# Eight weight pieces of a first fill, each loaded in two transfers with three in flight

### Which function is being tuned?

```python
x = x + tanh(g_xattn[0]) * L0_xattn(layernorm(x), ctx, Wq, Wk, Wv, Wo)     # 64x64 weights, windows of 16
x = x + tanh(g_ffn[0])   * L0_ffn(layernorm(x), gate, kernel, lora_A, lora_B, lora_A_shared, lora_B_shared)
x = x + tanh(g_xattn[1]) * L1_xattn(layernorm(x), ctx, ctx, mask, wq, wk, wv, wo)
x = x + tanh(g_ffn[1])   * L1_ffn(layernorm(x), router_w, A, B)

# L0_ffn: x @ kernel + bias + LoRA, with A_eff = sum_n gate[n] * lora_A[n], B_eff likewise
# L1_xattn: 32 query heads of 128, 8 key heads; wq and wo are 512x4096 and 4096x512, wk and wv 512x1024
```

### What was edited?

Each of the eight pieces of the first fill is loaded in two transfers, of two of its four steps, and each transfer has its own semaphore. Counted through all sixteen, a transfer waits for the landing of the one three places ahead; before, a piece waited for the piece two places ahead. The readers wait for both semaphores of a piece. The later fifteen pieces are still one transfer each. The order of the queue and the bytes are as they were.

```diff
--- before.py
+++ after.py
@@ -37,7 +37,8 @@
 SPAN = 2 * STRETCH
 PER_TURN = P // SPAN
 HALVES = 2
-APART = 2
+SHARES = 2
+AHEAD = 3
 GATED = 4
 OUTSIDE = -1e30
 SLOTS = BLOCKS // HALVES
@@ -241,7 +242,7 @@
             "score1", "lim1", "low1", "exp1", "rec1", "norm1", "pt1", "pt1_ev", "pv1", "oT_act", "oT_dve", "out1", "x3",
             "averager", "router_sum", "averaged", "centered", "t3", "t3_ev",
             "mid", "chain", "shifted", "expd", "weighed", "wT", "wT_ev", "delta", "x4", "g4", "stored")}
-        w_in = [al.sem(f"w{n}_in") for n in range(len(USES))]
+        w_in = [[al.sem(f"w{n}_{k}_in") for k in range(SHARES if n < RING else 1)] for n in range(len(USES))]
         block = ctx.enter_context(nc.Block())
 
         def piece(*use):
@@ -258,10 +259,14 @@
                            "kernel": ("ffn", HALVES - 1), "q": ("q1", i), "o": ("out1", i)}[kind]
             return s[name], value + 1
 
+        def await_piece(engine, *use):
+            for landed in w_in[PLACE[use]]:
+                engine.wait_ge(landed, 16)
+
         def split_high(act, *use, halves=range(2)):
 
             n = NTH[use]
-            act.wait_ge(w_in[PLACE[use]], 16)
+            await_piece(act, *use)
             if n >= PARTS:
                 act.wait_ge(*used(SPLIT[n - PARTS]))
             for half in halves:
@@ -325,11 +330,15 @@
                             sp.wait_ge(*low_made(before, half))
                     else:
                         sp.wait_ge(*used(before))
-                if APART <= n < RING:
-                    sp.wait_ge(w_in[n - APART], 16)
                 if n == GATED:
                     sp.wait_ge(s["pv0"], 1)
-                sp.dma_start(ring[:, n % RING], a["weights"][n]).then_inc(w_in[n], 16)
+                shares = len(w_in[n])
+                for k in range(shares):
+                    other = n * SHARES + k - AHEAD
+                    if other >= 0 and n < RING:
+                        sp.wait_ge(w_in[other // SHARES][other % SHARES], 16)
+                    steps = slice(k * KT // shares, (k + 1) * KT // shares)
+                    sp.dma_start(ring[:, n % RING, steps], a["weights"][n][:, steps]).then_inc(w_in[n][k], 16)
 
             def load_experts():
 
@@ -604,7 +613,7 @@
             def mix(total, done, use, c):
 
                 if c == 0:
-                    dve.wait_ge(w_in[PLACE[use]], 16)
+                    await_piece(dve, *use)
                     dve.tensor_scalar(total, piece(*use)[:, c], gcol[:, c:c + 1], None, ALU.mult).then_inc(s[done], 1)
                 else:
                     dve.wait_ge(s[done], c)
@@ -955,7 +964,7 @@
 
                 w = piece(*use)
                 if steps[0] == 0:
-                    pe.wait_ge(w_in[PLACE[use]], 16)
+                    await_piece(pe, *use)
                     pe.wait_ge(s["ctxT_in"], 16)
                 for k in steps:
                     last = pe.matmul(bank[:], ctxT[:, k], w[:, k], start=(k == 0), stop=(k == KT - 1))
@@ -1013,7 +1022,7 @@
             turn_rows(t1_ps, s["t1"])
             pe.wait_ge(s["kraw"], KV_CHUNKS)
             turn_k(0)
-            pe.wait_ge(w_in[PLACE["kernel", 0]], 16)
+            await_piece(pe, "kernel", 0)
             kern = piece("kernel", 0)
             halves = [slice(half * D // HALVES, (half + 1) * D // HALVES) for half in range(HALVES)]
 
@@ -1052,7 +1061,7 @@
             def project_q(g):
                 if g < PLAIN:
                     pe.wait_ge(s["xT"], 1)
-                    pe.wait_ge(w_in[PLACE["q", g]], 16)
+                    await_piece(pe, "q", g)
                     for k in range(KT):
                         last = pe.matmul(q_ps[g % 2][:], xnT[:, k], piece("q", g)[:, k], start=(k == 0), stop=(k == KT - 1))
                     last.then_inc(s["q1"], 1)
@@ -1134,7 +1143,7 @@
                 if heads[0] == 0:
                     for engine in range(2):
                         pe.wait_ge(*o_kept(g, engine))
-                    pe.wait_ge(w_in[PLACE["o", g]], 16)
+                    await_piece(pe, "o", g)
                     if g == 0:
                         pe.wait_ge(s["v1_ev"], KV_CHUNKS)
                 for h in heads:
```

### What does the profiler show before the change?

The page is one execution under the profiler, slowest core; times in us unless marked ns, Lnnn a source line. Parts: engine busy times, 40 slices in busy tenths (PEclk is TensorE's granted clock), DMA queues, the critical chain, the costliest instruction groups (busy, mean ns, idle before and its releaser), DMA issues.

```text
span 137.3 us, 2506 instructions; the slowest of 8 cores (132.8 to 137.3 us)
## 1 busy us (share of the span) xinstructions
PE 124.4 (91%) x941; PEld 81.5 (59%) x941; DVE 89.8 (65%) x183; ACT 65.6 (48%) x162; POOL 32.5 (24%) x43
## 2 busy tenths in 40 slices
PE   4899999689859997999999989999999998999882
PEld 4869984564348553445576537566474576667840
DVE  0464889645998054057756985594655977989752
ACT  3386417300500034516849772936639459692120
POOL 5100053830792002054005210502205022000010
PEclk9999999986985699999999999999999999999997
DMA  4589998389868999999999988959800000000002
GB/s 123 139 253 284 298 281 311 100 274 191 174 258 253 234 365 270 321 329 341 324 346 327 327 317 272 246 167 286 279 14 0 0 0 5 2 2 0 0 0 76
DMA packets 6235, 26.75 MB, mean 195 GB/s; under 512 B 1520, under 2 KB 2672, under 8 KB 3280
## 3 DMA queue, kind: packets, MB, share of 16 engines
q1 hardware_dynamic: 5792, 26.10, 61.6%
q10 hardware_dynamic: 432, 0.50, 1.3%
HBM read 26.34 MB, written 0.26 MB: 194 GB/s over the span
## 4 chain that ended last, share of the span: by engine, by line
PE 65%; ACT 12%; DVE 9%; issue 7%; DMA 4%; DVEq 0%; SPq 0%; ACTq 0%
PE products L949 15%; PE products L961 9%; PE products L900 5%; PE products L1141 5%; PE products L1057 5%; ACT S L477 5%; PE products L1022 4%; DMA ctx_rows<-in_ctx 4%; PE products L1071 3%; PE products L927 2%; ACT wh L269 2%; ACT qx L463 2%; DVE wl L281 2%; DVE qx L720 2%; PE products L856 1%
## 5 line engine op out<-in xcount | busy, mean ns | idle before, releaser
L584 POOL TENSOR_TENSOR qx<-qx,tables 128x256 f32<-128x256 f32 x16 | 14.8, 945 | 46.5 <-ACT qx L463 46.5
L281 DVE TENSOR_TENSOR wl<-ring,wh 128x1024 fp32r<-128x1024 f32 x20 | 23.5, 1216 | 0.0
L269 ACT ACTIVATE wh<-ring 128x1024 fp32r<-128x1024 f32 x20 | 20.7, 1052 | 0.0
L961 PE MATMUL products<-ring,ctxT 128*128 128x512 f32 x32 | 17.2, 649 | 0.0
L1141 PE MATMUL products<-ring,vT 128*128 128x512 f32 x32 | 15.0, 605 | 0.0
L477 ACT ACTIVATE S<-S,smax 128x64 f32<-128x64 f32 x32 | 10.7, 346 | 1.1 <-DVE smax L731 1.1
L143 POOL TENSOR_TENSOR norm_rstd<-norm_moments,norm_power 128x1 f32<-128x1 f32 x4 | 2.7, 674 | 34.7 <-DVE norm_moments L135 34.7
L1141 PEld LDWEIGHTS products<-ring,vT 128*128 128x128 f32 x32 | 5.7, 189 | 6.6 <-issue 6.6
L711 DVE TENSOR_TENSOR qx<-qx,tables 128x512 f32<-128x512 f32 x8 | 7.0, 874 | 3.4 <-ACT qx L463 3.3
L727 DVE SCALAR_TENSOR_TENSOR S<-products,cap 128x256 f32<-128x256 f32 x8 | 3.4, 422 | 8.2 <-PE products L1084 8.2
L484 ACT ACTIVATE S<-products 128x256 f32<-128x256 f32 x8 | 3.0, 380 | 11.5 <-PE products L1093 11.5
(11 more groups left out here) (152 smaller groups left out, 238.3 us busy)
## 6 DMA issues: line engine op xcount, KB each, us to landing
ring<-in_weights SPq DMA_DIRECT2D x23, 1024.0 KB, 10.6
x<-in_x SPq DMA_DIRECT2D x1, 256.0 KB, 3.1
ctx_rows<-in_ctx SPq DMA_DIRECT2D x1, 256.0 KB, 5.2
ctxT<-in_ctxT SPq DMA_DIRECT2D x1, 256.0 KB, 7.0
tables<-in_tables SPq DMA_DIRECT2D x1, 256.0 KB, 10.6
PT<-in_B_shared SPq DMA_DIRECT2D x1, 256.0 KB, 8.6
small<-in_small ACTq DMA_DIRECT2D x1, 228.0 KB, 5.4
small<-in_small ACTq DMA_DIRECT2D x1, 136.0 KB, 3.3
```

The costliest lines, as they stand in the source:

```text
L269: act.activation(parts(use)[0][:, steps], piece(*use)[:, steps], ACT.Copy).then_inc(s["w_hi"], 1)
L281: eng.tensor_tensor(low[:, steps], piece(*use)[:, steps], high[:, steps].bitcast(F32), ALU.subtract)\
L584: pool.tensor_tensor(qsin[:, g % 2, :, here], qraw[:, g % 2, :, there], half_table(sinq, half), ALU.mult)\
L961: last = pe.matmul(bank[:], ctxT[:, k], w[:, k], start=(k == 0), stop=(k == KT - 1))
```

### What were the times without the change?

| what | value |
|---|---|
| time, median of 3 runs | 140.37 us (139.35 to 142.04) |
| time of the profiled execution | 139.63 us |
| its span, slowest core (core 6) | 137.3 us; the 8 cores 132.8 to 137.3 us |
| core 1, core 3 | 133.0 us, 137.1 us |
| granted TensorE clock, core 1, 3, 6 | 0.999, 0.970, 0.956 |
| PE, DVE, ACT busy on core 6 | 91%, 65%, 48% of the span |
| loads read from HBM by core 6 | 26.34 MB, 194 GB/s over the span |
| a load of 1 MB, issue to landing | 10.6 us in the median |

### Faster or slower?

The edit cost 2.7% of the run time.

The changed kernel takes 143.49 us (median of 6, 142.84 to 144.7) where the kernel before takes 140.03 us (median of 6): a ratio of 1.027, interval 1.016 to 1.038. Timed once more beside the kernel before it was 1.019 (1.005 to 1.033). It is slower; both intervals leave open whether by more than 2%.

The account below looks back on a forecast made before the run. The prediction took the mask's load behind the first fill as the bound: 1.9 us later start and 1.9 us less wait sum to about 0, with 0.4 us on average off a TensorE stall. It forecast 140.0 us, range 137.0 to 143.2 us.

Parts of the forecast that it names:

- What bounds the kernel there: First fill: the mask's load, issued behind the eighth piece, holds VectorE's queue and the second residual and norm; TensorE awaits no piece.
- The mask is issued 1.9 us later: End of the first fill: the mask is issued after the seventh piece's first half lands, one half later, about 1.9 us.
- It then waits 1.9 us less: Mask's load behind the fill: 1.5 MB instead of 2 MB in flight ahead of it, so about 1.9 us less wait.
- the credit of 1.9 us: Mask's load behind the fill: the 1.9 us less wait, estimated from the mask's own 7.69 us behind 2 MB.
- Shorter queues shorten TensorE's stop: Core 6's 1.90 us stall between two matmuls, no data missing: shorter queues could shorten it, put at 0.4 us on average.
- the sum: Mask's path in the first fill: 1.9 us later to start, 1.9 us less to wait, about 0 together.
- The way to the other side: Last four halves: DMA engines run dry, about 0.8 us lost each, mask 3 us later, 143.4 us; slower by over 2%: 0.18.

### Why was the prediction wrong?

The prediction was 140.0 us, no change, within 137.0 to 143.2 us; 143.49 us was measured. The main cause of the loss is that the mask's load, which stands in the queue behind the eight pieces, lands 2.0 us later (VectorE starts on it at 48.8 instead of 46.8 us in the mean of the cores), while TensorE is done with its own work and waits. Moving that load alone one piece further back, with all pieces loaded as before, cost 3.0% (2.1 to 3.9%). Loading only the last four pieces in halves, the ones that the mask is issued behind, raised the slowest core from 136.7 to 140.0 us, counted on dies whose four cores kept their granted clock; loading only the first four in halves raised it to 137.1 us. It is not the only cause: with the mask loaded so early that nothing waits for it, a part of the loss stays, as the end of this section says.

**What bounds the kernel there: right.** The prediction named the mask, which VectorE waits for ahead of the second residual and norm. Before, five of eight cores waited on it and three on TensorE; in the changed kernel all eight waited on it in the first trace and six in the second.

**The mask is issued 1.9 us later: right.** It was issued at 39.1 us in the mean before and at 41.0 us after.

**It then waits 1.9 us less, since 1.5 MB and not 2 MB are ahead of it: wrong, and this is the step that failed.** From the issue to VectorE's start it took 7.8 us before and 7.8 us after, 7.6 us in a second trace. The prediction had divided one mask's 7.69 us by the bytes ahead of it, as if the wait were all queue. With fewer bytes in flight the queue also drained more slowly: from 41 to 48 us the mean over the cores went from 298 to 256 GB/s, and the DMA engines' busy share from 0.98 to 0.91. With four transfers in flight it was 300 GB/s and 0.97 again, the mask came at 47.8 us, and the loss fell to 1.0%. With only the last four pieces in halves, also with three in flight, it was 283 GB/s, and the wait was 7.3 us, 0.5 us less than before; so the credit of 1.9 us came out at 0 to 0.5 us. Which share of the unshortened wait is the slower rate, and which is a latency that no shorter queue takes away, was not tried.

**Shorter queues shorten TensorE's stop, 0.4 us on average: wrong.** TensorE's stops ahead of 48 us were 1.7 us in the mean before and 1.5 and 1.8 us in two traces after. They changed place: before, they stood inside the feed-forward product on three cores (1.6 to 3.0 us) and in the loop of small products at 27 to 31 us on five; after, in that loop on all eight (seven in the second trace). With only the first four pieces in halves TensorE started the feed-forward product at 38.1 instead of 36.7 us, and was done with its own work at 49.8 instead of 48.9 us. It is the smaller part of the loss, 0.4 us on the slowest core when alone and 1.1 us in the mean of the cores.

**What was not in the sum: the clock.** TensorE waited 3.4 to 4.0 us for the mask on five cores, came back at half clock on three of them, and lost 1.6 us more on each. The prediction counted a late mask at its own lateness. Of the 3.6 us between the slowest spans of the two traces, 0.6 us is a later turn to the second norm's rows, 1.6 us this half clock, and 1.4 us a granted clock of 0.81 in mid-kernel. The last is no work of the change: it is also in the trace of a kernel whose pieces are loaded as before, and in none of three traces of kernels with halves on another chip. Without it the profiled execution, 143.21 us, would have taken about 141.8 us, an estimate, which lies inside the range. So it is in part chance that the measured time fell outside; that the change would cost nothing is wrong all the same, by 1.9% (0.5 to 3.3%) in a second measurement.

**The way to the other side** was given as 143.4 us, by engines that run dry and a mask 3 us later. The engines did run less full, and the time was near, but partly by luck: the mask was 2.0 us late and not 3, and the two clocks made up the rest.

What stays open: with the mask loaded early the changed kernel got back only half of the loss in the mean of its cores (136.2 us before, 138.7 changed, 137.4 with the early mask), and 0.5 us of the time. Its slowest core then had a stop of 4.3 us in TensorE. With the mask loaded behind the fourth piece in both kernels, so that it was waited for in neither, the changed kernel was still 2.5 us slower (141.57 and 139.06 us), with stops of 2.5 us in the mean against 1.2 us. So the stops are a second way by which the halves cost time, and one that shows where the mask is out of the way. That the smaller transfers of the first four pieces delay TensorE's code fits the stops, but it was not shown, and how the rest divides between the stop and the clock was not separated.

### What carries over to other kernels?

A small load that stands last in a throttled queue inherits every change made to the throttle: look for who waits for it before changing how many transfers fly, or issue it early (in the kernel before, the mask behind the fourth piece gained 0.6%). An estimate of a wait from the bytes ahead of it needs a second point, with fewer bytes ahead, before it is subtracted. And the idle time that a late operand makes on TensorE is priced with the half clock that may follow it, here 1.6 us on top of 3.4 to 4.0 us, on three of five cores.

### What did the hardware show that was not expected?

TensorE stopped in the middle of a loop in which it waits for nothing, probably because its code was not there. On core 2 of the changed kernel it issued 23 of 128 products, stood 3.12 us, and went on; on the other cores it stopped behind the same product:

```profile
26.78 0.37 PE L936 MATMUL products<-PT,vT 32*32 32x64 f32 x23 [0.83 <-ACT PT L419]
30.27 1.52 PE L936 MATMUL products<-PT,vT 32*32 32x64 f32 x105 [3.12 <-issue]
```

In the DMA view of 27.75 to 28.00 us of that core, during the stop, one packet of the instruction queue stands among the weights:

```profile
q1 hardware_dynamic: 26, 0.08, 77.5%
q8 instruction: 1, 0.02, 24.4%
```

In the trace of before, cores 0, 3 and 5, where this packet came at 24.0 to 25.5 us, ran through the same loop without a stop, and core 2, where it came at 27.5 us, stopped for 2.70 us. It does not explain every stop: core 6, where it came at 24.5 us, stopped for 0.67 us. That the code is what TensorE waits for is read from this, not shown by a run that moves the code. The Trainium skill, "Runtime: NRT & Kernel Launch", section "Instruction fetch mechanics", says that the sequencer refills its code in blocks of 16 KiB through a DMA queue of its own, and that the cost is mostly hidden; the packet of 0.02 MB agrees with the block, but if it is TensorE's code, its cost was not hidden here behind the weights: stops of 0.6 to 3.1 us in this trace, and one of 4.3 us with the mask loaded early.

The granted clock of 0.81 came in mid-work, on some chips and not on others with nearly the same kernels: for about 8 us on one die and 15 us on the other in the changed kernel's first trace, and not at all in four traces taken on another chip. Where it stood to the end of the kernel, it did so on pairs of neighbouring cores (0 and 1, 2 and 3, and so on) and not always on whole dies: in all 23 recorded executions in which a core's mean clock was below 0.93, both cores of its pair were. With the last four pieces in halves, the cores of the two dies (0 to 3 and 4 to 7) in the trace:

```profile
core 0: 133.6 us, clock 0.999
core 1: 140.6 us, clock 0.960
core 2: 143.3 us, clock 0.878
core 3: 143.3 us, clock 0.880
core 4: 143.0 us, clock 0.863
core 5: 144.2 us, clock 0.875
core 6: 135.2 us, clock 0.986
core 7: 139.3 us, clock 0.975
```

Cores 2 to 5 stood at 0.81 from 60 us to the end; the lower mean clock of core 1 comes from half clock at 50 to 58 us, during and behind its wait of 6.4 us for the mask.
